# Layer 1's matmuls in the first convolution's idle PSUM bank, spread weights in three banks, and statistics taken in single steps

## The chip, the core and the metric

One Trainium2 chip; the program runs on one of its cores. Five engines work side by side and meet at semaphores: TensorE (PE, with its weight loads PEld), VectorE (DVE), ScalarE (ACT), GpSimd (POOL) and SyncE (SP), which here only issues DMAs. The metric is device time in microseconds, lower is better. One execution was also taken by the hardware profiler; the rows below are from it.

## The reference

Sixteen images of 32 channels and 256 x 256 pixels go through two layers with residuals. Both begin with a group normalisation over the whole image. Layer 0 mixes four operations per pixel, with weights from a router (a global gate and a per-pixel projection, softmax, the best two of four kept and renormalised); layer 1 is a plain 3x3 convolution.

```
def _forward(x, ...):                     # x is the normalised input
    g = jnp.mean(x, axis=(2, 3)); h = relu(g @ gw1.T + gb1); glog = h @ gw2.T + gb2
    slog = einsum('bchw,nc->bnhw', x, sw) + sb
    weights = softmax(glog + slog)        # then the best 2 of 4, divided by their sum: w
    out = x * w[:, 0:1]
    out = out + conv3x3(x, k1, kb1) * w[:, 1:2]
    out = out + conv3x3(x, k2, kb2, dilation 2) * w[:, 2:3]
    out = out + avgpool3x3(x) * w[:, 3:4]
x = x + _forward(_gn(x), ...)             # layer 0
x = x + conv3x3(_gn(x), weight) + bias    # layer 1
```

## The kernel before

An image stays in SBUF and is cut into 16 units of 16 rows; a unit has two tiles (t = 0 and 1) of 512 columns on 128 partitions (4 row phases x 32 channels). The program is a sequence of steps s = 16n + u, one per unit u of image n; tile t of step s has the number k = 2s + t. Five instruction streams, one per engine, are written out by hand in step order, with counting semaphores between them. Layer 1 runs LAG = 18 steps behind layer 0 in the same steps: step s does layer 0 of unit s and layer 1 of unit s - 18.

In a step TensorE does, in this order (`step`, L880): the transposes of the router weights of unit s+1 (L837), the logits of unit s+2 (L824), and then for each tile: the spread of the router weights of operations 1 and 2 to all channels (`p_w`, L847), the first convolution (`p_v1`, `vertical`, L856), the spread of operation 3, the dilated convolution (`p_dil`, L866), the pooling (`p_pool`, L876) and layer 1's convolution (`p_l1`, again L856). Operands are split into two f16 parts, high and low, so a convolution is 36 matmuls that go in 9 groups of four column tiles, and the pooling 6 such groups.

VectorE follows: three products with the router weights (`product_stages`: L600 for `p_v1`, L606 for `p_dil`, L612 for `p_pool`), the sum that finishes a tile of layer 0 (`sum_stages`, L573) and its statistics (L579), the residual of layer 1 (L589), the statistics of a later image's input (L392), and 13 short router stages (L507 to L563). The order of these within a tile is a string of letters in `step` (L631).

ScalarE copies spread weights out of PSUM (`op_weights`, L718) and makes the high parts (`split_tile`, L674 and L684). GpSimd makes the low parts (`low_part`, L759) and adds the dilated and the pooled product to a tile's sum (`add_weighted`, L766 and L769); it works strictly in the order low part of layer 0, the two additions of tile k, low part of layer 1.

Convolutions need rows of neighbouring units on other partitions: SyncE copies them from the ring of normalised rows (`norm`) into `seams` (two copies a unit, three where the ring wraps) and `dil_wins`. Two waits in its stream matter here. In step s it issues layer 1's copies for unit s - 17, which TensorE reads in step s + 1, after this line (L371; `ahead` is s - 17):

```
sp.wait_ge(lo_ready[1], split_needed(ahead))   # TU * (ahead + 1) + (1 if not the image's last unit)
```

so the first tile of the unit after `ahead` must have its low part, except at an image's last unit. On TensorE tile 0 of layer 1 waits for the copies' landing (`seams_in[1]`, L924).

The statistics of an image take a chain of small steps between VectorE, TensorE and ScalarE (`finish_stats`, `gate`): for the input of the next image all in the step with u = 12 (`stats_of_x_end`), for the end of layer 0 all in the step with u = 0 (`stats_of_out0_end`).

Of the kernel before, what the change touches and what calls it, by code (L numbers as in the profile page):

```python
# [28 lines left out]
P = 128  # L29
# [13 lines left out]
STAT_AHEAD = 20  # L43
# [17 lines left out]
def build(nc, x, gw1t, gb1, gw2t, gb2, sb_, swt, k1t, kb1, k2t, kb2, l1t, l1b, avg, ident, select, vpool, out):  # L61
# [13 lines left out]
    with ExitStack() as ctx:  # L75
# [23 lines left out]
        sel = [sb(f"sel{m}", [P, QU, P], F16) for m in range(1, N_OPS)]  # L99
# [35 lines left out]
        p_l1 = pb("p_l1", [P, QT, W])  # L135
        p_w = [pb(f"p_w{j}", [P, QT, W]) for j in range(2)]
# [13 lines left out]
        x_in = [sem(f"x_in{j}") for j in range(2)]  # L150
# [48 lines left out]
        N_TAPS = 3 * len(vertical_taps()) + B4 + N_OPS - 1  # L199

        small = [(avg_sb[:], avg), (idn[:], ident),
# [24 lines left out]
        def x_count(g):  # L226
            return 16 * (g // 2 + 1)
# [36 lines left out]
        def spread_bank(t, m):  # L264

            return (3 * t + m - 1) % 2

        def stats_of_x_end(s):

            n, u = place(s)  # L270
            return has(s) and u == 2 * NU - STAT_AHEAD and n + 1 < NS

        def stats_of_out0_end(s):

            return s % NU == 0 and 0 < s <= G
# [3 lines left out]
        def _(sp):  # L279
            def load_x(g):  # L280
                n, u = place(g)
                need(sp, x_in[g % 2], x_count(g) - 16)
                sp.dma_start(image[:, image_q(g), :], x[n, :, bass.ds(u * QU, QU), :]).then_inc(x_in[g % 2], 16)
# [8 lines left out]
            sp.wait_ge(stage_zero, N_OPS)  # L292
            for m in range(1, N_OPS):
                rows = slice(m * K_OP, (m + 1) * K_OP)
                sp.dma_start(sel[m - 1][rows, :, :].rearrange("p q m -> p (q m)"), select[rows, :]).then_inc(taps_in, 16)
# [49 lines left out]
            def step(s):  # L345
# [11 lines left out]
                if STAT_AHEAD <= s + X_AHEAD < G:  # L357
                    if has(s + X_AHEAD - IMAGE_UNITS):
                        sp.wait_ge(stored[s % 2], x_count(s + X_AHEAD - IMAGE_UNITS))
                    load_x(s + X_AHEAD)  # L360
# [15 lines left out]
            for j, s_ in enumerate(stored):  # L376
                sp.wait_ge(s_, x_count(G - 2 + j))
# [3 lines left out]
        def _(dve):  # L381
            def x_stats(g, t):
                j = g * TU + t
                n, u = place(g)
                if g < STAT_AHEAD:
                    dve.wait_ge(x_in[g % 2], x_count(g))
# [8 lines left out]
            for m in range(1, N_OPS):  # L395
                nc.vector.memset(sel[m - 1][:], 0.0).then_inc(stage_zero, 1)
# [95 lines left out]
            def gate(n):  # L492
# [4 lines left out]
                dve.wait_ge(stat_sum[0], 4 * n + 4)  # L497
                nc.vector.tensor_tensor(rbias[n % 2][:], p_stat[:, 4:8], sb_sb[:], ALU.add).then_inc(gate_ready, 1)
# [84 lines left out]
            def residual(j):  # L583

                if 0 <= j < G * TU:
# [3 lines left out]
                    nc.vector.scalar_tensor_tensor(dst, p_l1[:], 1.0 / (X_SCALE * W_SCALE), dst, ALU.mult,  # L589
# [32 lines left out]

            def step(s):
                router = router_stages(s + 2) if has(s + 2) else nothing()
                x_end = stats_of_x_end(s)
                ends = nothing()
                if x_end:
                    ends = itertools.chain(finish_stats(0, place(s)[0] + 1), gate(place(s)[0] + 1))
                elif stats_of_out0_end(s):
                    ends = finish_stats(1, s // NU - 1)  # L630
                for t, pattern in enumerate(("rsprsfrmfrmfrmfxr", "sprsfrmrrmfrrrmx")):  # L631
                    k = s * TU + t
                    streams = dict(s=sum_stages(k - 1), p=residual(k - LAG * TU - 1), m=product_stages(k),
                                   x=x_stage(s + STAT_AHEAD, t))
                    for name in pattern:
                        next({**streams, "r": router, "f": ends}[name], None)
                    assert all(next(stream, None) is None for stream in streams.values())
                assert next(router, None) is None and next(ends, None) is None
# [13 lines left out]
        def _(act):  # L652
# [11 lines left out]
            def split_tile(layer, g, t):  # L664
# [6 lines left out]
                if layer == 0:  # L671
                    act.wait_ge(x_in[g % 2], x_count(g))
# [13 lines left out]

# [307 lines left out]
```

## Time and profile before

| | us |
|---|---|
| median of 3 runs | 4770.05 (4764.08 to 4771.17) |
| profiled execution | 4767.38 |
| its span, first to last instruction | 4765.6 |
| TensorE busy | 4402.3 (92%) |
| VectorE busy | 3820.3 (80%) |
| ScalarE busy | 2904.4 (61%) |
| GpSimd busy | 2434.0 (51%) |
| mean granted TensorE clock | 0.979 |

The span is 1.8 us shorter than the execution's time; what lies around it is small. Busy shares are means over the head (loading, 63.7 us until the first transpose), 18 steps without layer 1, 238 steps with both layers, and 18 steps with layer 1 alone. Matmuls on four column tiles run at once, so busy TensorE time is not the sum of their durations.

### The profile page before, as it was taken

To read this page: it belongs to the slowest core of one execution; us is meant where nothing else is said; L and a number is where in the kernel's file an instruction comes from. 1 tells how busy PE (TensorE), PEld (TensorE's weight loads), DVE (VectorE), ACT (ScalarE), POOL (GpSimd) and SP (SyncE) were. 2 spreads that over 40 slices of the span, in tenths; PEclk is the share of its full clock that TensorE was granted. 3 is DMA by queue.
4 is the path that set the end of the run, shared out by engine and by line. 5 is a ranking of instruction groups with operands and counts; after the bars stand their busy time and mean duration, and the time that the engine had idled before them with its cause. 6 is when DMAs were issued, how large, how long until landed. Compare 5 with 4: busy or idle time off the path is not lost.

```text
span 4765.6 us, 206025 instructions
## 1 busy us (share of the span) xinstructions
PE 4402.3 (92%) x86720; PEld 2466.4 (52%) x86720; DVE 3820.3 (80%) x8955; ACT 2904.4 (61%) x4719; POOL 2434.0 (51%) x2052
## 2 busy tenths in 40 slices
PE   3889999999999999999899999989999899999996
PEld 2445555555555545555455555545555455555552
DVE  6778888888888878888788888878888787888872
ACT  3556666666666666666566666656666566666654
POOL 2445555455555545555455454545555454555552
PEclk9999999999999999999999999999999999999999
DMA  6558888798788878888788887988888788887865
GB/s 169 145 130 221 235 224 233 207 239 226 210 233 213 236 213 226 230 219 233 209 237 221 217 230 210 240 215 218 225 213 226 211 231 214 216 234 195 209 175 174
DMA packets 351295, 1019.90 MB, mean 214 GB/s; under 512 B 74672, under 2 KB 93328, under 8 KB 350352
## 3 DMA queue, kind: packets, MB, share of 16 engines
q1 hardware_dynamic: 350352, 1006.35, 79.7%
q8 instruction: 711, 11.65, 1.1%
q14 instruction: 232, 1.90, 0.1%
HBM read 258.43 MB, written 134.22 MB: 82 GB/s over the span
## 4 chain that ended last, share of the span: by engine, by line
PE 64%; DVE 21%; issue 10%; POOL 3%; DMA 1%; ACT 1%; SPq 0%; POOLq 0%; ACTq 0%; DVEq 0%
PE p_dil L866 18%; PE p_v L856 18%; PE p_l L856 9%; PE p_w L847 7%; PE p_pool L876 7%; DVE w_px L560 6%; DVE logit L554 4%; PE p_misc L824 3%; POOL base L769 2%; DVE w_px L563 2%; PE p_misc L837 1%; DVE image L589 1%; POOL base L766 1%; DVE image L573 1%; DMA seams<-norm 1%
## 5 line engine op out<-in xcount | busy, mean ns | idle before, releaser
L759 POOL TENSOR_TENSOR norm<-scaled,norm 128x512 f16<-128x512 f32 x1024 | 1134.9, 1108 | 1949.6 <-ACT norm L684 1932.9
L718 ACT ACTIVATE rw<-p_w 128x512 f32<-128x512 f32 x1536 | 863.2, 595 | 1547.4 <-PE p_w L847 1534.6
L856 PE MATMUL p_v<-seams,w_v 128*32 128x512 f16 x9216 | 1136.0, 390 | 0.0
L856 PE MATMUL p_l<-norm,w_l 128*32 128x512 f16 x9216 | 1099.4, 380 | 38.0 <-DVE image L589 23.2
L856 PE MATMUL p_v<-norm,w_v 128*32 128x512 f16 x9216 | 1132.6, 390 | 1.4 <-issue 1.3
L866 PE MATMUL p_dil<-dil_wins,w_v 128*32 128x512 f16 x18432 | 1110.6, 382 | 10.4 <-issue 10.4
L856 PE MATMUL p_l<-seams,w_l 128*32 128x512 f16 x9216 | 1100.9, 380 | 5.9 <-issue 5.9
L674 ACT ACTIVATE scaled<-image,coef 128x512 f32<-128x512 f32 x1024 | 829.2, 810 | 67.6 <-POOL norm L759 45.2
L684 ACT ACTIVATE norm<-image,coef 128x512 f16<-128x512 f32 x1024 | 824.6, 805 | 2.7 <-DMA seams<-norm 2.7
L769 POOL TENSOR_TENSOR base<-base,rw 128x512 f32<-128x512 f32 x512 | 660.2, 1289 | 297.3 <-DVE rw L612 276.6
L876 PE MATMUL p_pool<-seams,w_pool 128*32 128x512 f16 x6144 | 763.6, 380 | 0.7 <-issue 0.7
L876 PE MATMUL p_pool<-norm,w_pool 128*32 128x512 f16 x6144 | 759.9, 380 | 2.1 <-issue 2.1
L866 PEld LDWEIGHTS p_dil<-dil_wins,w_v 128*32 128x32 f16 x18432 | 522.2, 96 | 394.9 <-issue 23.8
L573 DVE TENSOR_TENSOR image<-p_v,base 128x512 f32<-128x512 f32 x512 | 353.5, 690 | 463.3 <-POOL base L769 463.2
L766 POOL TENSOR_TENSOR base<-base,rw 128x512 f32<-128x512 f32 x512 | 676.2, 1321 | 61.7 <-DVE rw L606 61.6
L856 PEld LDWEIGHTS p_v<-seams,w_v 128*32 128x32 f16 x9216 | 506.3, 98 | 308.3 <-issue 46.2
L856 PEld LDWEIGHTS p_l<-norm,w_l 128*32 128x32 f16 x9216 | 478.7, 95 | 347.7 <-DMA seams<-norm 26.4
L856 PEld LDWEIGHTS p_l<-seams,w_l 128*32 128x32 f16 x9216 | 502.5, 96 | 177.2 <-issue 9.5
L847 PE MATMUL p_w<-w_row,sel 128*32 128x256 f16 x12288 | 539.8, 277 | 15.1 <-ACT rw L718 9.5
L856 PEld LDWEIGHTS p_v<-norm,w_v 128*32 128x32 f16 x9216 | 478.5, 98 | 109.4 <-issue 2.9
L606 DVE SCALAR_TENSOR_TENSOR rw<-p_dil,kbs,rw 128x512 f32<-128x512 f32 x512 | 378.0, 738 | 167.1 <-PE p_dil L866 166.5
L876 PEld LDWEIGHTS p_pool<-norm,w_pool 128*32 128x32 f16 x6144 | 314.5, 95 | 212.2 <-issue 8.7
(90 smaller groups left out, 5487.0 us busy)
## 6 DMA issues: line engine op xcount, KB each, us to landing
seams<-norm SPq DMA_DIRECT2D x832, 325.0 KB, 5.3
dil_wins<-norm SPq DMA_DIRECT2D x1856, 130.0 KB, 3.5
image<-in_x SPq DMA_DIRECT2D x256, 512.0 KB, 5.7
out_y<-image SPq DMA_DIRECT2D x256, 512.0 KB, 3.9
xs<-in_x SPq DMA_DIRECT2D x472, 256.0 KB, 6.3
seams<-norm SPq DMA_DIRECT2D x192, 260.0 KB, 4.3
dil_wins<-norm SPq DMA_DIRECT2D x192, 97.5 KB, 3.1
seams<-norm SPq DMA_DIRECT2D x192, 65.0 KB, 4.1
```

The costliest lines, as they stand in the source:

```text
L573: nc.vector.tensor_tensor(image[:, image_q(g, t), :], p_v1[t][:], base[t][:], ALU.add).then_inc(out0_ready, 1)
L606: nc.vector.scalar_tensor_tensor(rw[2][:], p_dil[:], kbs[:, 1:2], rw[2][:], ALU.add, ALU.mult).then_inc(dil_weighted, 1)
L674: nc.scalar.activation(scaled[layer][:], src, ACT.Identity, bias=c[:, 3:4], scale=c[:, 2:3]).then_inc(scaled_ready[layer], 1)
L684: nc.scalar.activation(norm[layer][:, norm_q(u, t), HI, PADW:PADW + W], src, ACT.Identity, bias=c[:, 3:4], scale=c[:, 2:3]).then_inc(hi_re ...
L718: nc.scalar.activation(rw[m][:], p_w[spread_bank(k % TU, m)][:], ACT.Copy, scale=UNSCALE[m]).then_inc(rw_ready, 1)
L759: nc.gpsimd.tensor_tensor(dst[:, :, LO, :], scaled[layer][:], dst[:, :, HI, :], ALU.subtract).then_inc(lo_ready[layer], 1)
L766: nc.gpsimd.tensor_tensor(base[t][:], base[t][:], rw[2][:], ALU.add).then_inc(dil_added, 1)
L769: nc.gpsimd.tensor_tensor(base[t][:], base[t][:], rw[3][:], ALU.add).then_inc(pool_added, 1)
L847: last = mm(p_w[spread_bank(t, m)][b * C:b * C + C, g, :], sel[m - 1][:, t * QT + g, b * C:b * C + C], w_row[:], start=True, stop=True)
L856: last = mm(dst[b * C:b * C + C, :, :], weights[:, kw, wp, tap * C:tap * C + C], rows, start=m == 0, stop=m == len(todo) - 1)
L866: last = mm(p_dil[b * C:b * C + C, :, :], w_v2[:, kw, wp, C * (b // 2):C * (b // 2) + C], win[:, (EVEN, ODD)[b % 2], t * QT:t * QT + QT, x ...
L876: last = mm(p_pool[b * C:b * C + C, :, :], w_pool[:, kw % 2, tap * C:tap * C + C], rows, start=m == 0, stop=m == len(todo) - 1)
```

## The change

It has four parts.

- **Banks and order on TensorE.** The bank `p_l1` is gone. Layer 1's tile t writes the bank of the first convolution that the other tile uses (`l1_bank`), and stands ahead of the pooling instead of behind it. It waits for the previous tile's sum, and the first convolution waits for the residual of the tile before.
- **Spread weights.** Each operation has a bank of its own, and one matmul spreads to all 128 partitions from the 32 rows that hold that operation's weights: 6 matmuls a tile, ahead of the first convolution, for 24 in two places. `sel` becomes one tile, loaded by one copy.
- **Statistics.** Their chains are cut over several steps (u = 10 to 13 for the next image's input, counted from `X_END` = 10), with STAT_AHEAD 22 for 20 and four semaphores instead of two for the loads of x.
- **Order on VectorE, ScalarE and GpSimd.** The router stages of a tile come earlier, layer 1's residual is that of the same tile, and layer 1's split into high and low parts is done one tile later in both ScalarE's and GpSimd's stream (`split1`, `k - 1`). SyncE's waits are unchanged.

```diff
-STAT_AHEAD = 20
+STAT_AHEAD = 22
+X_LOADS = 4
...
-        p_l1 = pb("p_l1", [P, QT, W])
-        p_w = [pb(f"p_w{j}", [P, QT, W]) for j in range(2)]
+        p_w = [None] + [pb(f"p_w{m}", [P, QT, W]) for m in range(1, N_OPS)]
...
+        def l1_bank(j):
+            return p_v1[(j + 1) % 2]
+        X_END = 2 * NU - STAT_AHEAD
...
 @block.vector
-                for t, pattern in enumerate(("rsprsfrmfrmfrmfxr", "sprsfrmrrmfrrrmx")):
+                order = (("router", "router", "sum", "router", "router", "sum", "early", "product", "product", "router",
+                          "residual", "product", "router", "late", "x"),
+                         ("router", "router", "sum", "router", "router", "sum", "router", "product", "mid1",
+                          "router", "router", "product", "late1", "residual", "product", "x"))
...
-                    streams = dict(s=sum_stages(k - 1), p=residual(k - LAG * TU - 1), m=product_stages(k),
+                    streams = dict(sum=sum_stages(k - 1), residual=residual(k - LAG * TU),
...
 @block.scalar
+            def split1(k):
+                g, t = divmod(k - 1 - (LAG - SPLIT1) * TU, TU)
+                if has(g):
+                    split_tile(1, g, t)
...
-                    if has(s - LAG + SPLIT1):
-                        split_tile(1, s - LAG + SPLIT1, t)
+                    split1(k)
...
 @block.gpsimd
                     if has(s):
                         add_weighted(s * TU + t)
-                    if has(s - LAG + SPLIT1):
-                        low_part(1, s - LAG + SPLIT1, t)
+                    g1, t1 = divmod(s * TU + t - 1 - (LAG - SPLIT1) * TU, TU)
+                    if has(g1):
+                        low_part(1, g1, t1)
...
 @block.tensor
-            def spread(n, u, t, ops):
+            def spread(n, u, t):
...
+                for g in range(QT):
+                    for m in range(1, N_OPS):
+                        rows = slice(m * K_OP, (m + 1) * K_OP)
+                        last = mm(p_w[m][:, g, :], sel[rows, t * QT + g, :], w_row[rows, :], start=True, stop=True)
...
-                        spread(n, u, t, (1, 2))
+                        spread(n, u, t)
...
                         need(pe, out0_ready, k - 1)
+                        need(pe, out_ready, k - LAG * TU)
                         vertical(p_v1[t], w_v1, 0, u, t).then_inc(v1_psum, 1)
...
-                        spread(n, u, t, (3,))
...
                         dilated(u, t).then_inc(dil_psum, 1)
...
-                    if runs0:
-                        need(pe, pool_weighted, k)
-                        pooled(u, t).then_inc(pool_psum, 1)
                     if runs1:
...
-                        need(pe, out_ready, k - LAG * TU)
-                        vertical(p_l1, w_l1, 1, v, t).then_inc(l1_psum, 1)
+                        need(pe, out_ready, k - LAG * TU - 1)
+                        if live or k <= G * TU:
+                            need(pe, out0_ready, k)
+                        vertical(l1_bank(t), w_l1, 1, v, t).then_inc(l1_psum, 1)
+                    if runs0:
+                        need(pe, pool_weighted, k)
+                        pooled(u, t).then_inc(pool_psum, 1)
```

On TensorE, tile 0 of an ordinary step before (`w_l` are layer 1's weights, `w_v` the convolutions' of layer 0; equal pairs of rows are left out):

```order
L837 MATMUL p_misc<-idn,w_px 128x128 x2
L824 MATMUL p_misc<-w_sw,norm 128x4x4 x24
L847 MATMUL p_w<-w_row,sel 32x256 x16
L856 MATMUL p_v_0<-norm,w_v 32x512 x2
...
L847 MATMUL p_w<-w_row,sel 32x256 x8
L866 MATMUL p_dil<-dil_wins,w_v 32x512 x36
L876 MATMUL p_pool<-norm,w_pool 32x512 x2
...
L856 MATMUL p_l<-norm,w_l 32x512 x2
```

And of the changed kernel, the same tile of TensorE:

```order
L865 MATMUL p_misc<-idn,w_px 128x128 x2
L856 MATMUL p_misc<-w_sw,norm 128x4x4 x24
L874 MATMUL p_w<-w_row,sel 128x256 x6
L883 MATMUL p_v_0<-norm,w_v 32x512 x2
...
L893 MATMUL p_dil<-dil_wins,w_v 32x512 x36
...
L883 MATMUL p_v_1<-norm,w_l 32x512 x2
...
L903 MATMUL p_pool<-norm,w_pool 32x512 x2
```

Layer 1 moved ahead of the pooling and into bank 1 of the first convolution; the pooling is now the last thing of a tile.

On GpSimd, before, the stretch of the program in which layer 1's first low parts come (`norm0` and `norm1` are the two layers' rings, `base0` and `base1` the sums of tile 0 and tile 1):

```order
L766 TENSOR_TENSOR base0<-base0,rw2 128x512
L769 TENSOR_TENSOR base0<-base0,rw3 128x512
L759 TENSOR_TENSOR norm1<-scaled1,norm1 128x2x256
L759 TENSOR_TENSOR norm0<-scaled0,norm0 128x2x256
L766 TENSOR_TENSOR base1<-base1,rw2 128x512
L769 TENSOR_TENSOR base1<-base1,rw3 128x512
L759 TENSOR_TENSOR norm1<-scaled1,norm1 128x2x256
```

The same stretch of GpSimd in the changed kernel:

```order
L793 TENSOR_TENSOR base0<-base0,rw2 128x512
L796 TENSOR_TENSOR base0<-base0,rw3 128x512
L786 TENSOR_TENSOR norm0<-scaled0,norm0 128x2x256
L793 TENSOR_TENSOR base1<-base1,rw2 128x512
L796 TENSOR_TENSOR base1<-base1,rw3 128x512
L786 TENSOR_TENSOR norm1<-scaled1,norm1 128x2x256
```

The first low part of layer 1 stood behind tile 0's two additions and now stands behind tile 1's; every later one is shifted with it.

On VectorE, before, the end of tile 1 of an ordinary step:

```order
L600 SCALAR_TENSOR_TENSOR p_v1_1<-p_v1_1,kbs,rw1 128x512
L547 TENSOR_TENSOR top<-top 128x32
L550 RECIPROCAL rden<-top 128x32
L606 SCALAR_TENSOR_TENSOR rw2<-p_dil,kbs,rw2 128x512
L554 SCALAR_TENSOR_TENSOR logit<-expo,rden 128x128
L560 CAST w_px<-logit 128x16x8
L563 TENSOR_TENSOR w_px<-logit,w_px 128x16x8
L612 TENSOR_TENSOR rw3<-p_pool,rw3 128x512
```

And in the changed kernel:

```order
L556 SCALAR_TENSOR_TENSOR logit<-expo,rden 128x128
L602 SCALAR_TENSOR_TENSOR p_v1_1<-p_v1_1,kbs,rw1 128x512
L562 CAST w_px<-logit 128x16x8
L565 TENSOR_TENSOR w_px<-logit,w_px 128x16x8
L608 SCALAR_TENSOR_TENSOR rw2<-p_dil,kbs,rw2 128x512
L591 SCALAR_TENSOR_TENSOR image<-p_v1_1,image 128x512
L614 TENSOR_TENSOR rw3<-p_pool,rw3 128x512
```

The last router stages moved ahead of the dilated product, and the residual of the same tile stands right before the pooled product.

## Rows read from the trace of the kernel before

**Rows 1.** The page's chain that ended last: shares by engine.
```profile
PE 64%; DVE 21%; issue 10%; POOL 3%; DMA 1%; ACT 1%; SPq 0%; POOLq 0%; ACTq 0%; DVEq 0%
```

**Rows 2.** Windows of two steps: length, busy us (instructions), granted clock, DMA.
```profile
core 0: us, PE busy (x) PEld busy (x) DVE busy (x) ACT busy (x) POOL busy (x), PEclk, DMA share, GB/s
1895.21:1911.94 16.73, 16.64 (x339) 9.15 (x339) 14.38 (x34) 10.97 (x18) 9.54 (x8) 1.00 1.01 260
1979.12:2001.33 22.21, 18.39 (x346) 9.84 (x347) 18.21 (x51) 13.12 (x21) 7.37 (x7) 1.00 0.71 197
```

**Rows 3.** Timeline of TensorE: start us, us, instruction, idle time before it.
```profile
372.60 0.40 PE L837 MATMUL p_misc<-idn,w_px 128*128 128x128 f16 x2 [2.52 <-DVE w_px L563]
...
1895.21 0.29 PE L837 MATMUL p_misc<-idn,w_px 128*128 128x128 f16 x2
...
1896.02 0.62 PE L847 MATMUL p_w<-w_row,sel 128*32 128x256 f16 x16
...
1898.42 0.39 PE L847 MATMUL p_w<-w_row,sel 128*32 128x256 f16 x8
1898.64 2.12 PE L866 MATMUL p_dil<-dil_wins,w_v 128*32 128x512 f16 x36
1900.59 0.38 PE L876 MATMUL p_pool<-seams,w_pool 128*32 128x512 f16 x1
...
1901.89 0.38 PE L856 MATMUL p_l<-norm,w_l 128*32 128x512 f16 x1
...
1903.85 0.62 PE L847 MATMUL p_w<-w_row,sel 128*32 128x256 f16 x16
...
4609.98 0.29 PE L837 MATMUL p_misc<-idn,w_px 128*128 128x128 f16 x2
```

**Rows 4.** Timeline of GpSimd at the ends of two tiles.
```profile
1888.12 1.08 POOL L759 TENSOR_TENSOR norm<-scaled,norm 128x512 f16<-128x512 f32 x1
...
1895.89 1.28 POOL L769 TENSOR_TENSOR base<-base,rw 128x512 f32<-128x512 f32 x1 [1.16 <-DVE rw L612]
1897.12 1.10 POOL L759 TENSOR_TENSOR norm<-scaled,norm 128x512 f16<-128x512 f32 x1
```

**Rows 5.** Timeline of SyncE's queue: two issues of layer 1's row copies.
```profile
1890.10 1.20 SPq L319 DMA_DIRECT2D seams<-norm  x2
...
4402.58 1.15 SPq L319 DMA_DIRECT2D seams<-norm  x2
```

**Rows 6.** Timeline of VectorE from tile 0's pooled product to behind tile 1's.
```profile
1885.56 0.68 DVE L612 TENSOR_TENSOR rw<-p_pool,rw 128x512 f32<-128x512 f32 x1
...
1888.27 0.69 DVE L573 TENSOR_TENSOR image<-p_v,base 128x512 f32<-128x512 f32 x1 [1.24 <-POOL base L769]
...
1891.92 0.75 DVE L606 SCALAR_TENSOR_TENSOR rw<-p_dil,kbs,rw 128x512 f32<-128x512 f32 x1 [0.29 <-PE p_dil L866]
...
1895.07 0.68 DVE L612 TENSOR_TENSOR rw<-p_pool,rw 128x512 f32<-128x512 f32 x1
...
1897.27 0.69 DVE L573 TENSOR_TENSOR image<-p_v,base 128x512 f32<-128x512 f32 x1 [0.73 <-POOL base L769]
```

**Rows 7.** DMA issues of the stretch 4402.5 to 4402.9: KB, median us to landing.
```profile
seams<-norm SPq DMA_DIRECT2D x1, 325.0 KB, 3.5
```

**Rows 8.** The same of 4402.5 to 4403.4: both copies, the middle of the two.
```profile
seams<-norm SPq DMA_DIRECT2D x2, 325.0 KB, 4.0
```

**Rows 9.** The page's DMA issues: all copies of that size.
```profile
seams<-norm SPq DMA_DIRECT2D x832, 325.0 KB, 5.3
```

**Rows 10.** Windows in and behind idle stretches of TensorE; columns as in rows 2.
```profile
102.20:104.40 2.20, 0.02 (x1) 0.03 (x2) 2.13 (x5) 0.00 (x0) 1.71 (x2) 1.00 0.52 111
106.00:109.40 3.40, 3.40 (x44) 1.43 (x36) 2.36 (x10) 1.42 (x3) 0.34 (x1) 0.50 0.74 167
1765.10:1768.80 3.70, 0.02 (x2) 0.00 (x0) 1.25 (x3) 0.00 (x0) 2.31 (x2) 0.93 1.00 245
1768.80:1775.10 6.30, 3.97 (x62) 2.40 (x66) 2.73 (x9) 1.78 (x3) 0.00 (x0) 0.50 0.56 138
```

More of the change, by code:

```diff
@@ L98, in build @@
         w_pool = sb("w_pool", [P, 2, 2 * C], F16)
-        sel = [sb(f"sel{m}", [P, QU, P], F16) for m in range(1, N_OPS)]
+        sel = sb("sel", [P, QU, P], F16)
         idn = sb("idn", [P, P], F16)
@@ L149, in build @@
         init_step = sem("init_step")
-        x_in = [sem(f"x_in{j}") for j in range(2)]
+        x_in = [sem(f"x_in{j}") for j in range(X_LOADS)]
         xs_in = [sem(f"xs_in{j}") for j in range(X_TILES)]
@@ L290, in _ @@
                 sp.dma_start(dst, src).then_inc(consts_in, 16)
[L292 to L295, printed above, removed]
+            sp.wait_ge(stage_zero, 1)
             for k, b, kh in vertical_taps():
@@ L623, in step @@
             def step(s):
                 router = router_stages(s + 2) if has(s + 2) else nothing()
[L625 to L630, printed above, removed]
-                for t, pattern in enumerate(("rsprsfrmfrmfrmfxr", "sprsfrmrrmfrrrmx")):
+                stages = ends(s)
@@ L635, in step @@
-                    for name in pattern:
-                        next({**streams, "r": router, "f": ends}[name], None)
+                    streams = dict(sum=sum_stages(k - 1), residual=residual(k - LAG * TU),
+                                   product=product_stages(k), x=x_stage(s + STAT_AHEAD, t))
+                    for name in order[t]:
+                        next({**streams, **stages, "router": router}.get(name, nothing()), None)
                     assert all(next(stream, None) is None for stream in streams.values())
-                assert next(router, None) is None and next(ends, None) is None
+                assert next(router, None) is None
@@ L723, in step @@
                     k = s * TU + t
-                    if t == 1 and stats_of_x_end(s):
-                        hidden(place(s)[0] + 1)
                     if has(s):
@@ L730, in step @@
                         op_weights(k, 3)
[L731 removed]
+                    if t == 1 and x_event(s, 1) is not None:
+                        stats_root(0, x_event(s, 1))
+                    if t == 1 and x_event(s, 2) is not None:
+                        hidden(x_event(s, 2))
+                    if t == 1 and has(s + 1) and out0_event(s) is None:
                         weights_row(s + 1)
@@ L878, in pooled, with step @@
                 return last
-            def step(n, u, first=0, last=0):
+            def step(n, u):
                 live = not isinstance(n, int)
```

128 lines of the change are left out of this document (75 added, 53 removed).

## The prediction, before the changed kernel ran

> **What bounds the kernel now.** I read the chain of waits first: TensorE holds 64% of it, VectorE 21% [rows 1]. Then one step with both layers in TensorE's timeline [rows 3]. From the transposes (1895.21) to the first spread (1896.02) 0.81 us; spread and first convolution 2.40; second spread 0.22; dilated convolution 1.95; pooling 1.30; layer 1 1.96, up to the next spread (1903.85). A tile is 7.83 us and two tiles with the head of the step 16.47; the step takes 16.73 [rows 2]. The missing 0.26 is TensorE waiting at the transposes for the router weights `w_px`, the last of VectorE's router stages; at 372.60, ahead of the steps with layer 1, this wait is 2.52 us. So an ordinary step is TensorE's: VectorE is busy 14.38 of 16.73 us, ScalarE 10.97, GpSimd 9.54 [rows 2].
>
> The steps with both layers run from 372.60 to two steps behind 4609.98, at 4643.4: 4270.8 us for 238 steps (14.875 images), 17.94 a step or 287 an image. Sixteen ordinary steps would be 268, so about 19 us an image go to the steps with statistics: one of them takes 22.21 us, in which TensorE is busy 18.39 and VectorE 18.21 [rows 2].
>
> **The change part by part.** *Spread.* 24 matmuls a tile in two places took 0.66 us (0.44 as the part of the 2.40 that nine groups of 0.22, as in layer 1's 1.96, leave, and 0.22), six groups of 0.11. Now there are 6 matmuls on row strips of 32. If three run at once it is two groups, 0.22; if they run one by one, 0.66. The trace has no such matmul. I take 0.33, nearer to groups that run at once, as all do in [rows 3], and keep both ends.
>
> The Trainium skill bears on this in TensorEngine Tiling (Array Packing), Key Properties: tiles work in parallel, but changing the tiling mode drains the engine. The change adds two such switches to a tile, from column strips to row strips and back. No row here shows that switch; an estimate with one matmul's tail each (0.38 less 0.22 [rows 3]) would be 0.22 + 2 x 0.16 = 0.54 us a tile instead of 0.33.
>
> *Router order and statistics.* The last router stages now stand ahead of the dilated product, so the wait of 0.26 goes; of the 19 us an image for statistics most would go, since each chain is cut over several steps.
>
> *Layer 1's row copies.* This is the term that decides. In the step before the one that reads them, SyncE waits for the low part of the first tile of the unit after, then issues the copies. Before, GpSimd made that low part at the end of tile 0: 1888.12 to 1889.20 [rows 4], copies issued from 1890.10 [rows 5], read by layer 1 of the next step at 1901.89 [rows 3], 11.8 us later. The change moves that low part one tile later, behind the additions of tile 1, and these wait for the pooled product, whose matmuls are now the last of the tile. SyncE's condition stays. At the reading end layer 1 moves ahead of the pooling. Both eat the 11.8 us. I follow one step, with S the start of tile 0's layer 1.
>
> - Layer 1 and pooling: 1.96 + 1.30 = 3.26; results 0.16 behind the last start (0.38 less 0.22) and 0.04 for the semaphore: VectorE's pooled product of tile 0 at S + 3.46.
> - From there to the pooled product of tile 1 VectorE has the same set of instructions as before, only in another order: 1885.56 to 1895.07, 9.51 us, less the two idle stretches 1.24 and 0.29 [rows 6], is 7.98. One wait stays: the sum comes 2.20 us behind a pooled product (1895.07 to 1897.27), and the new order puts about 2.0 us of work between, so 0.2. S + 11.65.
> - TensorE's own end of tile 1: 3.26 + 0.33 + 1.96 + 1.95 + 1.96 + 1.30 = S + 10.76, results at 10.92. VectorE is 0.7 later and sets the chain, so the spread's price within 0.22 to 0.66 changes nothing.
> - GpSimd's addition starts 0.82 behind that product (1895.07 to 1895.89), the low part 1.23 later (1897.12) and takes 1.10 [rows 4]: S + 14.80. SyncE issues at 14.9.
> - Landing: at 4402.58, with the queues nearly empty as they will be at this place (what SyncE issued before will have had some 6 us), the first copy took 3.5 us [rows 7], the mean of both was 4.0 [rows 8], so the second 4.5; issued 0.5 later, both are there 5.1 us after the first issue. Units at which the ring wraps (6 of 16) have a third copy; I take 5.8 for them. From below 4.0 (all as fast as the first, 3.5 + 0.5), from above 5.8 and 6.5 by the page's median of 5.3 [rows 9]. S' = S + 20.0, or 20.7 with three copies.
> - TensorE is ready for it at 10.76 + 0.81 + 0.33 + 1.96 + 1.95 = S + 15.8. It stands 4 to 5 us idle in every such step.
>
> An image's last unit needs no neighbour and its copies go a tile earlier, so one step in 16 lacks the wait; there the chain for layer 0's statistics lies on VectorE, and I give it 18 us (bounds 15.8 and 21.5). The other 15 average (9 x 20.0 + 6 x 20.7) / 15 = 20.3.
>
> *The clock.* Idle time of this length costs more than itself: after 2.2 us without matmuls the granted clock was 0.50, that is 1.2 GHz, from 106.0 to 109.4, and after 3.7 us it was 0.50 over 6.3 us [rows 10]. Stretches like the first would come in nearly every step. 3.4 us at half clock lose 1.7 us of TensorE's work; in layer 1 and pooling behind S all of it delays the chain, later on 0.7 is VectorE's slack, and a part may fall into the idle time. Bounds 0 and 1.7; I take 1.2, since the low stretch at 106.0 lay wholly in work. A step is then 21.5.
>
> *Statistics on the new chain.* VectorE's 18.21 against 14.38 us [rows 2] are 3.8 more for one chain of statistics; wherever it stands between the two pooled products it now delays the copies. 4 us an image (0 to 8).
>
> Sum: an image is 15 x 21.5 + 18 + 4 = 344.5, against 287. 14.875 images: 5124. Head and first 18 steps: 372.6 before; 17 waits of the 2.52 kind shrink, partly, since VectorE has 13 us of work in these steps too: 350 (330 to 375). The last 18 steps, 4643.4 to 4765.6, are 122; no pooled product stands in GpSimd's way there: 120. Together 5594; with the 1.8 us around the span 5596. The median of the runs lay 2.7 above the profiled execution: 5600.
>
> **The rivals.** *The copies are in time* (faster). They would have to land within 15.8 - 14.9 = 0.9 us of their issue, or my count of which low part SyncE waits for is off by one. Then TensorE sets a step of 16.47 - 2 x 0.33 = 15.8, VectorE's 14.4 being below it, and with 6 us an image left for statistics: 14.875 x 259 + 350 + 120 + 5 = 4330. Against it: the count was made from both streams, and no copy is near 0.9 [rows 7 to 9]. The drains named above would add 2 x 0.21 a step, and this rival would come to 4430.
>
> *The clock costs nothing*: the low stretch falls into the idle time it follows from. 15 x 20.3 + 22 = 326.5 an image, 5330. For it: idle and low time can overlap; against it the busy low stretches [rows 10].
>
> *Short landing*: all copies in 4.0 and 4.6 us, the step 19.2 + 1.0: 5310. For it the first copy [rows 7], against it the second [rows 8]. With no clock loss either, 19.1 a step, it would be 5080. The Trainium skill, DMA: Bandwidth & Descriptors, has a fit of 2.0 us fixed plus bytes at 436 GB/s; an estimate from it is 2.8 us a copy, below every row shown here, and by it the time would be some 160 us shorter than this rival's. Still slower: without a clock loss the kernel before is matched only at a step of (287 - 22) / 15 = 17.7, a landing of 2.8 us with three copies included.
>
> *Worse*: copies at the page's median and the whole 1.7 us: 22.7 a step, 5950.
>
> **How the numbers follow.** Forecast 0.60; clock for nothing or short landing 0.22; worse 0.07; copies in time 0.07; a wait so short that the time stays between 4770 and 5100, 0.04. The time is the forecast's, 5600. The range of 8 in 10 takes in the two milder rivals, most of the way to both together (5080), and two thirds of the way to the worse one: 5150 to 5850. Runs of the kernel before differ by 0.15%, so 0.2%, about 10 us, is what counts as no change: faster 0.07, same 0.01, slower 0.92.
>
> **What would show it.** Right: TensorE idle 4 us in front of layer 1's tile 0 in nearly every step, released by the DMA of `seams`; steps of 20 to 22 us, one in 16 shorter; SyncE's issue of these copies 3 us behind the end of the pooling; a mean clock near 0.92; VectorE's last pooled product behind TensorE's pooling. Statistics steps no longer stand out. Wrong: steps near 16 us and layer 1 following the dilated convolution without a gap; or gaps there with the clock at 1.00; or VectorE idle behind the pooling, TensorE setting the chain.

## The result, and the profile after

| | before | changed |
|---|---|---|
| median (us) | 4770.61 (4764.08 to 4772.19, 4 runs) | 5809.99 (5802.09 to 5815.22, 4 runs) |
| span of the profiled execution | 4765.6 | 5800.3 |
| TensorE / VectorE busy | 92% / 80% | 80% / 76% |
| mean granted TensorE clock | 0.979 | 0.891 |

The changed kernel takes 1.218 times as long, 95% interval 1.216 to 1.220. The forecast was 5600, the range 5150 to 5850.

The page of the changed kernel: busy time per engine, and the granted clock in 40 slices.

```profile
PE 4667.5 (80%) x77504; PEld 2132.7 (37%) x77504; DVE 4412.6 (76%) x8952; ACT 2901.1 (50%) x4719; POOL 2420.5 (42%) x2052
...
PEclk9998888888889888888888889888888888889889
```

Its chain that ended last, by engine, to be held against [rows 1]:

```profile
DVE 27%; PE 27%; DMA 17%; POOL 13%; issue 12%; SPq 3%; DVEq 0%; ACT 0%; POOLq 0%; ACTq 0%
```

TensorE's share fell from 64% to 27%, and DMA and GpSimd, 1% and 3% before, now hold 30%: the chain goes round through VectorE, GpSimd, a copy and TensorE. The waits of the changed kernel name the place (engine, line, what it waited for: total us, times, longest):

```profile
PEld p_v L883 <- DMA seams<-norm: 954.6, 226, 10.3
...
PE p_v L883 <- DMA seams<-norm: 869.9, 226, 9.8
```

226 waits of about 4 us for layer 1's row copies, in 238 steps with both layers. In the kernel before, such waits came to 10.7 us in all, 7 of them:

```profile
PE p_l L856 <- DMA seams<-norm: 10.7, 7, 1.7
```

Two neighbouring ordinary steps as windows, columns as in [rows 2], where such a step was 16.73 us with VectorE busy for 14.38:

```profile
2245.93:2268.63 22.70, 18.68 (x306) 8.28 (x303) 16.98 (x34) 10.97 (x18) 9.45 (x8) 0.85 0.71 188
2268.63:2290.17 21.54, 17.69 (x306) 8.54 (x302) 16.99 (x35) 10.97 (x18) 9.76 (x9) 0.92 0.71 187
```

One round of the chain in the timelines. TensorE: the wait, and the next step's.

```profile
2255.17 0.61 PE L883 MATMUL p_v<-norm,w_l 128*32 128x512 f16 x2 [4.02 <-DMA seams<-norm]
...
2255.57 0.63 PE L883 MATMUL p_v<-norm,w_l 128*32 128x512 f16 x2
...
2260.49 0.38 PE L903 MATMUL p_pool<-seams,w_pool 128*32 128x512 f16 x2
...
2268.63 0.29 PE L865 MATMUL p_misc<-idn,w_px 128*128 128x128 f16 x2
...
2277.72 0.61 PE L883 MATMUL p_v<-norm,w_l 128*32 128x512 f16 x2 [3.85 <-DMA seams<-norm]
```

VectorE: the pooled products of tile 0 and tile 1.

```profile
2261.15 0.69 DVE L614 TENSOR_TENSOR rw<-p_pool,rw 128x512 f32<-128x512 f32 x1 [1.20 <-PE p_pool L903]
...
2269.31 0.68 DVE L614 TENSOR_TENSOR rw<-p_pool,rw 128x512 f32<-128x512 f32 x1
```

GpSimd: the addition behind tile 1's pooled product, and the low part of layer 1.

```profile
2270.29 1.28 POOL L796 TENSOR_TENSOR base<-base,rw 128x512 f32<-128x512 f32 x1
2271.54 1.11 POOL L786 TENSOR_TENSOR norm<-scaled,norm 128x512 f16<-128x512 f32 x1
```

SyncE: the copies, issued as soon as that low part ends.

```profile
2272.72 3.57 SPq L321 DMA_DIRECT2D seams<-norm  x4
```

From 2255.17 it goes 5.98 us to the first pooled product, 8.16 to the second, 0.98 to the addition, 2.43 to the issue and 5.00 to the next start of layer 1: 22.55. At that start the spacing of the groups is 0.40 (2255.17 to 2255.57) instead of the 0.22 of [rows 3]. Windows of the idle stretch, of the work behind it and of the rest, same columns, give the clock of each:

```profile
2251.15:2255.17 4.02, 0.00 (x1) 0.00 (x0) 3.73 (x8) 1.72 (x3) 1.38 (x2) 0.78 1.01 233
2255.17:2260.26 5.09, 5.09 (x48) 1.86 (x52) 0.69 (x1) 0.00 (x0) 0.95 (x1) 0.50 0.85 189
2260.26:2268.63 8.37, 8.37 (x154) 3.72 (x147) 7.38 (x14) 5.46 (x9) 3.47 (x3) 1.00 0.83 244
```

0.50 is the lower of the clock's two levels, 1.2 GHz, and it lies in the stretch of the step that the chain runs through.

### The profile page after: what moved, and what is told of

The parts are those of the page before. It is cut to its first block, busy times and chain, and to the rows that moved or that the text cites. A ratio compares the mean times of both kernels' runs of the same rounds, so it can differ in the third digit from the quotient of the medians.

```text
span 5800.3 us, 187744 instructions
## 1 busy us (share of the span) xinstructions
PE 4667.5 (80%) x77504; PEld 2132.7 (37%) x77504; DVE 4412.6 (76%) x8952; ACT 2901.1 (50%) x4719; POOL 2420.5 (42%) x2052
## 4 chain that ended last, share of the span: by engine, by line
DVE 27%; PE 27%; DMA 17%; POOL 13%; issue 12%; SPq 3%; DVEq 0%; ACT 0%; POOLq 0%; ACTq 0%
PE p_v L883 18%; DMA seams<-norm 17%; PE p_pool L903 7%; POOL base L796 5%; POOL norm L786 4%; POOL base L793 4%; DVE logit L556 4%; DVE rw L608 3%; DVE expo L541 3%; DVE image L575 3%; DVE p_v L602 3%; DVE bst L394 3%; SPq L321 2%; DVE rden L552 1%; PE p_dil L893 1%
## 5 line engine op out<-in xcount | busy, mean ns | idle before, releaser
L883 PE MATMUL p_v<-norm,w_l 128*32 128x512 f16 x9216 | 1439.4, 471 | 879.1 <-DMA seams<-norm 869.9
L883 PE MATMUL p_v<-seams,w_l 128*32 128x512 f16 x9216 | 1439.3, 471 | 0.0
L796 POOL TENSOR_TENSOR base<-base,rw 128x512 f32<-128x512 f32 x512 | 657.6, 1284 | 1298.4 <-DVE rw L614 1278.7
L793 POOL TENSOR_TENSOR base<-base,rw 128x512 f32<-128x512 f32 x512 | 650.6, 1271 | 1137.8 <-DVE rw L608 1137.8
L591 DVE SCALAR_TENSOR_TENSOR image<-p_v,image 128x512 f32<-128x512 f32 x512 | 351.4, 686 | 1013.8 <-PE p_v L883 1013.8
L883 PEld LDWEIGHTS p_v<-norm,w_l 128*32 128x32 f16 x9216 | 514.1, 112 | 1618.3 <-DMA seams<-norm 954.6
L903 PE MATMUL p_pool<-norm,w_pool 128*32 128x512 f16 x6144 | 834.6, 410 | 0.0
L903 PE MATMUL p_pool<-seams,w_pool 128*32 128x512 f16 x6144 | 834.2, 410 | 0.0
L893 PEld LDWEIGHTS p_dil<-dil_wins,w_v 128*32 128x32 f16 x18432 | 494.9, 95 | 515.5 <-issue 20.9
L883 PEld LDWEIGHTS p_v<-seams,w_l 128*32 128x32 f16 x9216 | 509.2, 112 | 39.3
L614 DVE TENSOR_TENSOR rw<-p_pool,rw 128x512 f32<-128x512 f32 x512 | 351.2, 686 | 220.8 <-PE p_pool L903 220.8
L515 DVE TENSOR_TENSOR beats<-logit 128x96 f32<-128x96 f32 (+2 forms) x768 | 488.7, 688 | 8.8
L883 PEld LDWEIGHTS p_v<-seams,w_v 128*32 128x32 f16 x9216 | 423.3, 96 | 38.7 <-issue 0.7
```

Of the source, the lines that this page charges most:

```text
L515: s.mark(nc.vector.tensor_tensor(b[:, d:N_OPS, :], logit[:, 0:N_OPS - d, :], logit[:, d:N_OPS, :], ALU.is_ge))
L591: nc.vector.scalar_tensor_tensor(dst, l1_bank(j)[:], 1.0 / (X_SCALE * W_SCALE), dst, ALU.mult, ALU.add).then_inc(out_ready, 1)
L614: nc.vector.tensor_tensor(rw[3][:], p_pool[:], rw[3][:], ALU.mult).then_inc(pool_weighted, 1)
L793: nc.gpsimd.tensor_tensor(base[t][:], base[t][:], rw[2][:], ALU.add).then_inc(dil_added, 1)
L796: nc.gpsimd.tensor_tensor(base[t][:], base[t][:], rw[3][:], ALU.add).then_inc(pool_added, 1)
L883: last = mm(dst[b * C:b * C + C, :, :], weights[:, kw, wp, tap * C:tap * C + C], rows, start=m == 0, stop=m == len(todo) - 1)
```

## The experiments

Each was timed against the kernel before, run beside it on one chip. None leaves out part of the computation. Where steps are averaged by their u, a step goes from one group of transposes to the next, and the mean is over the 236 such steps with both layers.

**1. Layer 1's split back in its own tile.** Only an image's first unit has both its tiles in t = 1. The theory: the row copies come late because their low part is made one tile later, and this alone makes the step 22 us. The rival: VectorE's new order, or its residual in front of the pooled product, sets the step.

```diff
+        def layer1_tiles(k):
+            g, t = divmod(k - (LAG - SPLIT1) * TU, TU)
+            if not has(g):
+                return []
+            if g % NU == 0:
+                return [] if t == 0 else [(g, 0), (g, 1)]
+            return [(g, t)]
...
             def split1(k):
-                g, t = divmod(k - 1 - (LAG - SPLIT1) * TU, TU)
-                if has(g):
+                for g, t in layer1_tiles(k):
                     split_tile(1, g, t)
...
-                    g1, t1 = divmod(s * TU + t - 1 - (LAG - SPLIT1) * TU, TU)
-                    if has(g1):
+                    for g1, t1 in layer1_tiles(s * TU + t):
                         low_part(1, g1, t1)
```

> The changed kernel with one part undone: layer 1's high and low parts stand again in the tile they had before (only an image's first unit keeps both its tiles in tile 1, since its coefficients come there). Row-copy theory: the low part that SyncE waits for is ready 8 us earlier, layer 1's copies land before TensorE needs them, the idle stretch in front of layer 1's tile 0 and the low clock that follows it go, and a step is TensorE's 15.8 to 16.0 us; 4330 to 4480 us. Rival, VectorE's new order or its residual in front of the pooled product sets the step: it stays above 20 us, 5500 or more.

Measured: 4731.98 us (4730.31 to 4740.98), 0.9936 of before (0.9912 to 0.9960). The wait of 869.9 us shrank to 56.5:

```profile
PE p_v L889 <- DMA seams<-norm: 56.5, 40, 9.8
```

So the late split accounts for 1078 of the changed kernel's 5810 us. But the time expected was missed by 250 us or more. The chain and a window of two ordinary steps of this kernel:

```profile
DVE 58%; issue 16%; PE 14%; DMA 5%; SPq 4%; ACT 2%; POOL 1%; DVEq 0%; ACTq 0%; POOLq 0%
```

```profile
1845.02:1861.97 16.95, 16.18 (x306) 7.81 (x303) 16.78 (x34) 11.09 (x18) 9.46 (x8) 1.00 0.86 236
1861.97:1878.92 16.95, 16.18 (x306) 7.80 (x303) 16.78 (x34) 11.10 (x18) 9.47 (x8) 1.00 0.76 191
```

VectorE is busy 16.78 of 16.95 us and sets the step, with the same 34 instructions that took 14.38 before. Nor did the statistics get cheaper: over an image the steps sum to 288.2 us, 17 above sixteen of 16.95.

**2. The idle stretch filled with matmuls.** In the changed kernel, 15 matmuls of 512 columns stand in front of the wait; they write the pooling's bank, which the pooling overwrites. The theory: the lower clock behind the wait costs the chain about 2 us a step. The rival: low clock and idle time overlap and cost little.

```diff
+FILL = 15
...
+                        if t == 0 and runs0:
+                            need(pe, pool_weighted, k)
+                            for _ in range(FILL):
+                                mm(p_pool[:].rearrange("p q w -> p (q w)"), idn[:], sel[:].rearrange("p q m -> p (q m)"),
+                                   start=True, stop=True)
                         if t == 0:
                             pe.wait_ge(seams_in[1][v % 2], seams_count(n + (u - LAG) // NU, v))
```

> The changed kernel with 15 matmuls of 512 columns (3.2 us) put into TensorE's idle stretch in front of layer 1's tile 0; they write the pooling's bank, which the pooling then overwrites. Clock theory: of the 5.50 us from the start of layer 1's tile 0 to VectorE's pooled product about 2.0 are half clock; with the stretch filled the clock stays at 1.00, the stage takes 3.5 us and a step about 20.4: 5310 to 5420 us. Rival, the clock costs nothing because the stage waits for something else: 5780 to 5830, the stage still 5.5 us.

Measured: 5521.43 (5513.97 to 5531.64), ratio 1.1596 (1.1554 to 1.1639), mean clock 0.985. TensorE, then VectorE, at one such place:

```profile
2099.47 3.41 PE L964 MATMUL p_pool<-sel,idn 128*128 128x512 f16 x15
2103.54 0.40 PE L884 MATMUL p_v<-norm,w_l 128*32 128x512 f16 x2 [0.66 <-DMA seams<-norm]
```

```profile
2107.03 0.69 DVE L615 TENSOR_TENSOR rw<-p_pool,rw 128x512 f32<-128x512 f32 x1 [0.61 <-PE p_pool L904]
```

The first pooled product now starts 3.49 us behind layer 1 (means over the steps with u = 2 to 14: 3.56 for 5.49), and most ordinary steps take 20.2 us, where the mean was 22.3: the clock's price is about 2.0 us a step. The whole gained less than the 5310 to 5420 us expected, because some steps grew: the step with u = 1, which has no such wait, went from 18.8 to 20.9, that with u = 10 from 23.0 to 24.8. In the first the fill is plain work. In the second TensorE already waits 3.23 us for a statistics value just ahead of the fill, and the fill itself then runs at a granted clock of 0.50, for 5.78 us, where the changed kernel waited 0.68 us for the copies:

```profile
2204.04 5.78 PE L964 MATMUL p_pool<-sel,idn 128*128 128x512 f16 x14
```

**3. Tile 1's pooled product ahead of the residual.** The theory: on a chain through VectorE, moving one 0.68 us instruction off it shortens each step by nearly that.

```diff
-                          "router", "router", "product", "late1", "residual", "product", "x"))
+                          "router", "router", "product", "late1", "product", "residual", "x"))
```

> The changed kernel with VectorE's pooled product ahead of layer 1's residual in tile 1. If VectorE is late at that product, as the trace has it (8.16 us from tile 0's pooled product to tile 1's, whatever the clock), the copies are issued 0.6 us earlier: 223 to 238 steps, 5660 to 5690 us. Rival, TensorE's pooling sets that product because of the half clock: 5795 to 5820.

Measured: 5713.64 (5711.21 to 5725.71), ratio 1.1999 (1.1955 to 1.2043), less of a gain than the 5660 to 5690 us expected; the mean of the steps with u = 2 to 14 fell from 22.51 to 22.03. Between the two products it gained 0.54 (8.33 to 7.79, means over these steps), but the addition then came 1.45 instead of 0.96 behind the second. GpSimd shows why:

```profile
2210.60 1.27 POOL L793 TENSOR_TENSOR base<-base,rw 128x512 f32<-128x512 f32 x1 [2.08 <-DVE rw L608]
2211.95 1.29 POOL L796 TENSOR_TENSOR base<-base,rw 128x512 f32<-128x512 f32 x1
```

The addition (L796) stands directly behind that of the dilated product (L793), which becomes the next limit. That VectorE, and not TensorE's pooling, held tile 1's product is confirmed, since the product moved by 0.54; on the way to the addition all but 0.05 of it was given back. The rest of the gain, 0.41 us a step, lies between layer 1 and tile 0's pooled product (5.49 to 5.08), the stretch of the low clock (mean clock 0.910 for 0.891); why it is smaller there was not pursued.

**4. The shift alone, in the kernel before.** Only layer 1's split one tile later, on ScalarE and GpSimd.

```diff
-                    if has(s - LAG + SPLIT1):
-                        split_tile(1, s - LAG + SPLIT1, t)
+                    g1, t1 = divmod(k - 1 - (LAG - SPLIT1) * TU, TU)
+                    if has(g1):
+                        split_tile(1, g1, t1)
...
-                    if has(s - LAG + SPLIT1):
-                        low_part(1, s - LAG + SPLIT1, t)
+                    g1, t1 = divmod(s * TU + t - 1 - (LAG - SPLIT1) * TU, TU)
+                    if has(g1):
+                        low_part(1, g1, t1)
```

> The kernel before with one part of the change alone: layer 1's high and low parts one tile later. Row-copy theory, from rows of before: tile 1's pooled product stands 9.9 us behind the start of layer 1's tile 0, the copies are issued 3.25 us later and land after 5.1 or 5.8: a step of 18.2 to 18.9 us instead of 16.7, and up to 1 us more where the idle stretch of 1.5 to 2.2 us pulls the clock down; 5050 to 5350 us. Rival, the shift only hurts together with layer 1 ahead of the pooling, since the copies had 11.8 us in hand: 4760 to 4850.

Measured: 5243.48 (5239.0 to 5249.64), ratio 1.1005 (1.0965 to 1.1044). TensorE's wait, now in front of layer 1 at its old place behind the pooling, and the clock over two ordinary steps:

```profile
2059.86 0.39 PE L858 MATMUL p_l<-norm,w_l 128*32 128x512 f16 x2 [1.76 <-DMA seams<-norm]
```

```profile
2051.25:2088.32 37.07, 33.62 (x677) 18.15 (x677) 29.11 (x67) 21.95 (x36) 19.10 (x16) 1.00 0.78 204
```

The shift costs 478 us by itself. The remaining 560 are the rest of the change on top of it. That they come above all from layer 1 being read ahead of the pooling is argued, and no run isolates it: the wait shown grows from 1.8 to 4.0 us, and in these two steps the clock stayed at 1.00, while behind the wait of 4.0 it was 0.50. Other steps of this run do have longer waits, up to 4.1 us, and its mean clock is 0.959, for 0.979 before.

**5. Router stages away from GpSimd.** Experiment 1 (its edit is left out below) with the small router stages moved from behind the pooled product, where GpSimd works, to places in which it is idle. The theory: VectorE's extra 2.4 us are instructions held up by GpSimd, and the step falls to 16. The rival: VectorE has that work anyway.

```diff
-                order = (("router", "router", "sum", "router", "router", "sum", "early", "product", "product", "router",
-                          "residual", "product", "router", "late", "x"),
-                         ("router", "router", "sum", "router", "router", "sum", "router", "product", "mid1",
+                order = (("router", "sum", "sum", "router", "router", "early", "product", "router", "router", "router",
+                          "product", "residual", "product", "late", "x"),
+                         ("sum", "sum", "router", "router", "product", "mid1", "router", "router", "router",
                           "router", "router", "product", "late1", "residual", "product", "x"))
...
```

> The kernel with layer 1's low parts back in their tile (4732 us), with VectorE's router stages moved away from GpSimd's additions: the sum and its statistics come first in a tile, the two-input stages behind them. Theory from the trace: router instructions with two SBUF inputs that stand right behind the pooled product last until GpSimd's instruction ends (1073 and 755 ns for comparisons that took 253 and 217 before), VectorE is busy 17.0 us a step instead of 14.4 and sets the step. With the stages moved VectorE's busy time is 14 to 15 us a step, TensorE sets it at 15.9 to 16.3, and the statistics step with u = 10 loses its 5 us; 4350 to 4500 us. Rival, the statistics chains or the DMAs set it: 4650 to 4750.

Measured: 4756.16 (4752.37 to 4768.9), ratio 0.9991 (0.9974 to 1.0008). A miss, the time is no better than experiment 1's: VectorE's busy time fell from 4352.4 to 3871.8 us, yet the step stayed at 17.0. Its window and VectorE's two sums:

```profile
1876.07:1893.07 17.00, 16.09 (x307) 7.88 (x303) 14.72 (x34) 11.08 (x18) 9.38 (x8) 1.00 0.85 227
```

```profile
1879.41 0.69 DVE L583 TENSOR_TENSOR image<-p_v,base 128x512 f32<-128x512 f32 x1 [0.90 <-POOL base L803]
...
1888.01 0.69 DVE L583 TENSOR_TENSOR image<-p_v,base 128x512 f32<-128x512 f32 x1 [1.07 <-POOL base L803]
```

With the router gone from there, VectorE stands idle for GpSimd's addition: the held-up instructions had only filled that wait. Either way VectorE loses the same 2 us.

**6. The new places of the router stages alone, in the kernel before.** The theory: VectorE's instructions grow as in the changed kernel, and VectorE sets the step. The rival: only TensorE's wait of 0.26 us at the transposes goes.

```diff
-                for t, pattern in enumerate(("rsprsfrmfrmfrmfxr", "sprsfrmrrmfrrrmx")):
+                for t, pattern in enumerate(("rrsprrsfmfmrfmrfx", "rrsprrsfrmrrmfmx")):
```

> The kernel before with VectorE's router stages in the changed kernel's places and nothing else changed. Theory: the same lengthening behind the pooled product, VectorE busy about 17 us a step, which then sets it instead of TensorE's 16.7: 4850 to 5000 us. Rival, only the wait of 0.26 us at the transposes goes, since earlier stages are all that changes: 4680 to 4760.

Measured: 4882.03 (4877.43 to 4889.57), ratio 1.0257 (1.0228 to 1.0286); an ordinary step takes 17.4 us:

```profile
1926.39:1943.79 17.40, 16.82 (x339) 9.22 (x339) 17.23 (x34) 11.07 (x18) 9.59 (x8) 1.00 0.88 224
```

Without the shift, these places by themselves cost 2.6%, and VectorE, 14.38 busy before, is full at 17.23.

**7. Something else in the wait.** Experiment 5 with the statistics of a tile's sum moved to the end of the next product group, in front of the sum that waits; the old place is kept in the few steps where a statistics chain needs it, and two of tile 1's router stages go behind its first product. The theory: a 0.68 us instruction that GpSimd does not hold up fills the wait, and TensorE sets the step again.

```diff
+                order = (("router", "sum", "router", "router", "product", "router", "router", "router",
+                          "product", "residual", "product", "late", "x", "sum"),
+                         ("sum", "product", "router", "router", "router", "router", "router",
+                          "router", "router", "product", "late1", "residual", "product", "x", "sum"))
+                if out0_event(s) is not None or x_event(s, 0) is not None:
...
```

> The kernel with layer 1's low parts back in their tile and the router clear of GpSimd (4756 us), with one more move on VectorE: layer 0's statistics of a tile stand behind the input's statistics, in the 0.9 us in which VectorE waits for GpSimd's addition in front of each sum. Theory: that round trip through GpSimd is part of VectorE's own chain (busy 14.4 us a step, two waits of 0.9, in all 17.0) and sets the step; with the wait filled twice by 0.6 us a step falls to 16.0 to 16.3: 4520 to 4620 us. Rival, TensorE, ScalarE or the DMAs hold the step at 17.0: 4730 to 4780.

Measured: 4631.42 (4613.87 to 4641.45), ratio 0.9714 (0.9685 to 0.9744), the fastest of all, a little above the range expected. Its chain and an undisturbed step:

```profile
PE 53%; DVE 12%; DMA 11%; SPq 9%; issue 6%; POOL 5%; ACT 3%; ACTq 0%; POOLq 0%; DVEq 0%
```

```profile
1826.44:1842.45 16.01, 16.01 (x307) 7.72 (x303) 14.84 (x34) 10.87 (x18) 9.39 (x9) 1.00 0.79 201
```

TensorE is busy for all of the 16.01 us; the steps with u = 2, 5, 9 and 14 average 16.0 to 16.2. What is left of the time is above all in u = 0 (22.3), 1 (18.6), 8 (18.7) and 15 (20.7), which were not pursued.

## Why the prediction was right, and where its numbers were off

The mechanism was the one named, and it was shown: the row copies became late by the shift of the low part (experiment 1 takes it away, experiment 4 does it alone), with the round from layer 1 over VectorE, GpSimd and SyncE back to layer 1. The terms of that round, forecast and measured (means over the steps with u = 2 to 14, from the starts of the instructions in the rows above):

| term | forecast | measured |
|---|---|---|
| layer 1 to the pooled product of tile 0, at full clock | 3.46 | 3.5 (experiment 2) |
| clock, in the same stretch | 1.2 (0 to 1.7) | 2.0 |
| to the pooled product of tile 1 | 8.2 | 8.2 in most steps (mean 8.3) |
| to GpSimd's addition | 0.82 | 0.96 |
| addition to issue | 2.43 | 2.42 |
| issue to layer 1 | 5.1, or 5.8 with three copies (mean 5.4) | 5.4 |
| ordinary step (here without u = 10 and 12) | 21.5 | 22.3 |

- *The clock* was the step that was mis-sized. The prediction took 1.2 us and held 1.7 for the most, from a low stretch of 3.4 us, although its own rows also have one of 6.3 us [rows 10]. In the two steps shown, 5.1 us (above) and 3.0 us (below) at 0.50 lay behind the wait, in the nine groups of layer 1 and the six of the pooling, where every group delays the chain; at half clock they cost 2.5 and 1.5 us, 2.0 in the mean. A part did fall into the idle time, as the prediction allowed (the granted clock was already 0.78 in the wait of 4.02), but what was left cost more than the 1.7 held for the most. The 0.8 us over the forecast, in 15 steps an image, are 12 of the 14.8 us by which an image exceeded it (359.3, not 344.5). Over 14.875 images 14.8 us make 220; the head was 18 shorter than assumed (332.4, not 350) and the tail 4 longer, which leaves the 206 us between the summed 5596 and the profiled execution's 5802.

```profile
2277.72:2280.70 2.98, 2.98 (x32) 1.12 (x36) 0.00 (x0) 0.00 (x0) 1.09 (x1) 0.50 1.01 239
```

- *VectorE between the products* came out at 8.2 for a wrong reason. The prediction kept the old durations and a rest of 0.2 for the wait on GpSimd. The wait did go (the sum's idle time for GpSimd over all tiles fell from 463.2 us to 7.6), but the instructions that stand in its place grew by as much (`expo` from 0.28 to 0.86 us and `top` from 0.21 to 1.00, while the CAST shrank from 1.19 to 0.21; last section): VectorE's busy time on this stretch is 8.06 us for 7.88. The two errors cancelled here, which is luck.
- *Landing.* Issue to layer 1 held, with the page's median for these copies at 4.5 us, down from the 5.3 of [rows 9]. The 2.8 that the prediction worked out from the Trainium skill, DMA: Bandwidth & Descriptors (Anatomy of one DMA — SWDGE (gpsimd) path), was not reached by it; the page gives that fit for DMAs issued from GpSimd, and these are issued from SyncE.

```profile
seams<-norm SPq DMA_DIRECT2D x832, 325.0 KB, 4.5
```

- *Statistics* were given 4 us an image and took 5.6 (u = 0, 10, 12 and 15 over an ordinary step); they still stood out in u = 12 (24.0) and 15 (25.4), against what the prediction expected. That most of the 19 us would go was wrong: experiment 1, without the late copies, still has 17.
- *The step with u = 1*, given 18 us, took 18.8.
- *The spread* takes 0.42 us a tile for 0.66, forecast 0.33. As predicted it changed nothing here, since VectorE's second product (2269.31) is 0.7 behind the start of TensorE's next step (2268.63).
- *The rivals.* "The clock costs nothing" fell with experiment 2, and "short landing" with the 5.4 us. "Copies in time" was given 4330 and would have been wrong even with its condition met: experiment 1 meets it and takes 4732. Its TensorE step of 15.8 is nearly reached in experiment 7 (16.0), but its claim that VectorE's 14.4 lies below that failed: the rows of before had shown it: 14.38 us busy [rows 2], and 1.24, 0.29 and 0.73 idle for GpSimd and TensorE [rows 6], are 16.64 of the 16.73 us, so that VectorE had almost no slack (experiment 5 shows that the waits for GpSimd are none).
- *Sums.* Three side figures do not follow from the prediction's own terms: a step of 19.1 gives 5060 us, not 5080, and the worse rival's 22.7 gives 5870, not 5950; and by its round SyncE issues 4.0 us behind the end of the pooling (14.9 less 10.92), not 3. The forecast does not hang on them, but the range does: two thirds of the way to 5870 would have ended it near 5780, just below the time measured. That the time lies in the range is in part luck.

With the shift undone, the changed kernel's other parts leave the time within 1% of before (experiment 1, 0.9936); with VectorE's order adapted too they gain 2.9% (experiment 7).

## What to carry to other kernels

When an instruction is moved later on one engine, follow it to the transfer that its result releases and to the reader of that transfer, and add up the whole round: here one low part moved by one tile closed a loop of 22 us through VectorE, GpSimd, SyncE, a DMA and TensorE, which no busy share shows. A wait long enough to lower TensorE's clock is paid twice when the work behind it is on the same chain. And before filling an engine's wait with "free" instructions, look at what the other engine does during that wait: filler that it holds up is no filler, while one that it leaves alone is.

## What the hardware showed that was not expected

**Short VectorE instructions wait for GpSimd inside their own duration.** VectorE's groups by form: of before, then of the changed kernel (busy us, mean ns).

```profile
L560 DVE CAST w_px<-logit 128x128 f16<-128x128 f32 x256 | 284.7, 1112 | 8.8
...
L513 DVE TENSOR_TENSOR beats<-logit 128x64 f32<-128x64 f32 x256 | 55.5, 217 | 0.0
...
L542 DVE TENSOR_TENSOR top<-expo 128x64 f32<-128x64 f32 x256 | 53.9, 210 | 0.1
...
L522 DVE TENSOR_TENSOR top<-top 128x32 f32<-128x32 f32 x256 | 46.6, 182 | 0.0
```

```profile
L515 DVE TENSOR_TENSOR beats<-logit 128x64 f32<-128x64 f32 x256 | 274.6, 1073 | 0.0
L544 DVE TENSOR_TENSOR top<-expo 128x64 f32<-128x64 f32 x256 | 219.1, 856 | 8.8
...
L524 DVE TENSOR_TENSOR top<-top 128x32 f32<-128x32 f32 x256 | 203.6, 795 | 0.0
...
L562 DVE CAST w_px<-logit 128x128 f16<-128x128 f32 x256 | 64.9, 254 | 0.1
```

The same instruction takes 217 or 1073 ns, 1112 or 254, by where it stands, and there are more of the long ones in the changed kernel: VectorE's busy time rose by 592 us in all (3820.3 to 4412.6), with nearly the same instructions. One case in the timelines of the changed kernel, VectorE and GpSimd:

```profile
2251.20 1.07 DVE L524 TENSOR_TENSOR top<-top 128x32 f32<-128x32 f32 x1
```

```profile
2251.12 1.10 POOL L786 TENSOR_TENSOR norm<-scaled,norm 128x512 f16<-128x512 f32 x1 [1.17 <-ACT norm L706]
```

The VectorE instruction ends at 2252.27, GpSimd's at 2252.22. This holds throughout: of the 256 comparisons of L515 with 64 columns, 239 last 1.1 to 1.3 us, and each of these ends 0.08 to 0.09 us behind the end of a GpSimd instruction; the other 17 overlap with none and take 0.21 to 0.22 us. Not every instruction is held: the sums of L573 in the kernel before, which read PSUM, all take 676 to 693 ns, though 439 of the 512 lie beside a GpSimd instruction for most of their time. The time for which an instruction is held counts as busy, so a VectorE at 92% (experiment 1) was not one with 92% of work. The statistics instruction of 512 columns has means of 661 to 695 ns in every run, which is why it could fill the wait in experiment 7. The Trainium skill, SBUF — State Buffer, SBUF: two separate sides, says that a VectorE instruction in a two-port mode or with two SBUF inputs (the latter against a GpSimd instruction that reads SBUF) and GpSimd exclude each other for the whole instruction. The trace agrees with such a block (1073 for 217 ns); which of the two conditions an instruction meets, no run here shows.

**Switching between column and row tiles is cheap.** TensorE around the new spread, in the changed kernel:

```profile
2260.70 0.38 PE L903 MATMUL p_pool<-seams,w_pool 128*32 128x512 f16 x2
2261.02 0.39 PE L874 MATMUL p_w<-w_row,sel 32*128 32x256 f16 x6
2261.34 0.40 PE L883 MATMUL p_v<-norm,w_v 128*32 128x512 f16 x2
```

From the last group of the pooling to the spread it is 0.32 us, where groups are otherwise 0.22 apart, and from the spread to the first convolution again 0.32, where two groups of 256 columns are 0.22 of it. So each switch costs about 0.1 us, the three row strips of a group run at once (they start within 0.01 us of one another), and a tile's spread comes to 0.42. The drain of which the prediction spoke with the Trainium skill, TensorEngine Tiling (Array Packing), Key Properties, agrees with this, but the cost is smaller than its estimate of 0.16, and the total lies between the 0.33 taken and that estimate's 0.54. Whether it is the drain or the new form's weight load, no run separates.
